# Adjacency kernel on 8 cores: the row list made by one-hot products instead of a scatter through DRAM

### What is the reference?

```python
# x (8192, 128) f32, adj (8192, 8192) f32: a diagonal, and one entry in 4096 beside it; the rest is 0
a_hat = adj + eye(8192)
dinv = sum(a_hat, axis=1) ** -0.5
a_norm = dinv[:, None] * a_hat * dinv[None, :]
support = x @ W.T + b
y = x + a_norm @ support
out = (y - mean(y)) / sqrt(var(y) + 1e-5)          # along the 128 features
```

### What was edited?

- The list in DRAM, its scatters, its early part and both ways of reading it back are gone. Seven windows of 8 tiles are ranked. A rank is split into a slot (rank & 127) and a group (rank >> 7); TensorE multiplies one-hot matrices of slots with one-hot matrices of groups that hold the node's number, and the sum over tiles is the list, in PSUM, in the layout that the gathers read.
- `slot_rank` permutes the slots: the ranks of a group lie spread over the partitions. Before, rank r lay on partition r.
- `BOUND` says which groups are closed after each window; if a window's nodes don't reach it, the next rank skips to it. The first gather waits for window 4, which is listed in batch 22.
- 13 groups run without branches, in the order 0 to 12; more groups go through a branch that isn't taken here. The ring for the rows holds 3 groups (before 2, and group 0 in places of its own).
- `table` is now the transposed slice alone (rows of 4096 B), and x stands ahead of the adjacency rows, in the first of four parts of 2080 columns (8320 B). Parts before had 8192 B and rows of `table` 4608 B.
- A streamed batch holds rows 2p and 2p+1 on partition p, 8 KB in one piece (before: rows p and p + 128).
- VectorE adds 6 of 8 column blocks for the own degrees, and TensorE counts the other 2 by a product with ones. ScalarE writes its unused output as bf16 to SBUF (before: to PSUM).
- The own block's products are spread over the first 8 groups (before: ahead of all groups).

```diff
+BOUND = (1, 3, 4, 6, 8, 9)
+GROUPS = 13
+FIRST_GATHER = 4
+GRING = 3
 # sync: the stream
-                             table[b * B * P:(b + 1) * B * P, 0:OWN].rearrange("(k p) i -> p k i", p=P))\
+                             own_t[b * B * P:(b + 1) * B * P].rearrange("(p k) i -> p k i", k=B))\
 # gpsimd
+            nc.gpsimd.iota(slot_rank[:], pattern=[[8, 2], [64, 2], [1, 8], [16, 4]], base=0, channel_multiplier=0)
-            for k in range(TILES):
...
-                pool.wait_ge(rank_ready, k // B + 1)
-                nc.gpsimd.indirect_dma_start(
-                    out=row_list, out_offset=bass.IndirectOffsetOnAxis(ap=rank_at[:, k:k + 1], axis=0),
-                    in_=row_entry[:, k], in_offset=None, bounds_check=last_listed, oob_is_err=False)\
-                  .then_inc(scattered, 16)
+            def gather(g):
+                pool.wait_ge(at_ready, max(window_of(g), FIRST_GATHER) + 1)
+                if g >= TRING:
+                    pool.wait_ge(multiplied, g - TRING + 1)
+                nc.gpsimd.indirect_dma_start(out=t_rows(g), ..., in_=own_t, ...)
                 for h in range(H):
+                    if g >= GRING:
+                        pool.wait_ge(v_summed, (g - GRING) * H + h + 1)
+                        pool.wait_ge(a_summed, (g - GRING) * H + h + 1)
+                        if h == 0:
+                            pool.wait_ge(x_turned, g - GRING + 1)
+                    nc.gpsimd.indirect_dma_start(out=a_part(g, h), ..., in_=rest[h], ...)
+            for g in range(GROUPS):
+                gather(g)
+                if g == GRING - 1:
+                    pool.wait_ge(own_deg_ready, 1)
+                    nc.gpsimd.tensor_tensor(own_dinv[:], own_deg[:], neg_half[:], ALU.pow).then_inc(own_dinv_ready, 1)
+                if g >= GRING:
+                    root(g - GRING)
 # vector, one window of 8 tiles
+                nc.vector.tensor_scalar(rank_slot[:], rank[:], P - 1, None, ALU.bitwise_and)
+                nc.vector.tensor_scalar(rank_group[:], rank[:], 7, None, ALU.arith_shift_right)
+                nc.vector.tensor_tensor(group_hot[:], group_no ... , rank_group ... , ALU.is_equal)
+                nc.vector.tensor_tensor(slot_hot[:], slot_rank ... , rank_slot ... , ALU.is_equal)
+                nc.vector.tensor_tensor(group_hot[:], group_hot[:], marked_no ... , ALU.mult)
+            def list_rows(w):
+                dve.wait_ge(indexed, w + 1)
+                nc.vector.tensor_tensor(row_sum[:], row_sum[:], ps_idx, ALU.add).then_inc(sum_ready, 1)
+                nc.vector.tensor_copy(row_at[:, new], row_sum[:, new]).then_inc(at_ready, 1)
 # tensor
+            def index_rows(w):
+                for t in range(WT):
+                    done = nc.tensor.matmul(ps_idx, slot_hot[:, t], group_hot[:, t], start=t == 0, stop=t == WT - 1)
+                done.then_inc(indexed, 1)
+            def count_columns(tile, tiles, last=False):
+                for r in tiles:
+                    done = nc.tensor.matmul(ps_own_deg[:, r:r + 1], tile[:, r * P:(r + 1) * P], one[:],
+                                            start=False, stop=last and r == tiles[-1])
```

More of the change, by code:

```diff
@@ L46 @@
 CRING = 4
-H = 4
[L48 to L52, removed]
-TRING = 4
[L54 to L58, removed]
+WT = 8
+W = TILES // WT
+WB = WT // B
+BOUND = (1, 3, 4, 6, 8, 9)
+GROUPS = 13
+ALL_GROUPS = TILES
+FIRST_GATHER = 4
+DVE_TILES = 6
+VC = DVE_TILES * P
+H = 4
+ROW = N + F
+PART = ROW // H
+START = (F,) + (0,) * (H - 1)
+V_COLS = (900,) + (960,) * (H - 1)
+GRING = 3
+TRING = 4
+EXTRA_AT = 6
 EPS = 1e-5
@@ L66, in build_program @@
     nc = bass.Bass("TRN2", target_bir_lowering=False)
-    rest = nc.dram_tensor("rest", [REST * H, HALF], F32, kind="ExternalInput").ap()
-    table = nc.dram_tensor("table", [REST + 1, TABLE], F32, kind="ExternalInput").ap()
+    own_t = nc.dram_tensor("own_t", [REST + 1, OWN], F32, kind="ExternalInput").ap()
+    rest = [nc.dram_tensor(f"rest{h}", [REST, PART], F32, kind="ExternalInput").ap() for h in range(H)]
     own_cols = nc.dram_tensor("own_cols", [OWN, OWN], F32, kind="ExternalInput").ap()
@@ L153, in build_program @@
         own_in = [sem(f"own_in{k}") for k in range(OWN_BATCHES)]
[L154 to L160, removed]
+        a_in = [sem(f"a_in{k}") for k in range(GRING * H)]
+        t_in = [sem(f"t_in{k}") for k in range(TRING)]
         pre_set = sem("pre_set")
@@ L189, in build_program @@
         own_dinv_ready = sem("own_dinv_ready")
+        own_scales = sem("own_scales")
         own_s_ready = sem("own_s_ready")
+        x_scaled = sem("x_scaled")
+        base_ready = sem("base_ready")
         x_turned = sem("x_turned")
@@ L245, in own_rows, with closed, window_of, extra_groups @@
             return ps_out[:, at:at + F]
-        def groups(eng, length, body, g=1):
-            if g < TILES:
-                with eng.If(length > g * P):
+        def closed(w):
+            return BOUND[w] if w < len(BOUND) else ALL_GROUPS
+        def window_of(g):
+            return next(w for w in range(W) if g < closed(w))
+        def extra_groups(eng, body, g=0, length=None):
+            if length is None:
+                eng.wait_ge(count_ready, 1)
+                length = eng.value_load(extra_count[0:1, 0:1])
+            if GROUPS + g < ALL_GROUPS:
+                with eng.If(length > (GROUPS + g) * P):
                     body(g)
[L252 to L256, removed]
+                    extra_groups(eng, body, g + 1, length)
         @block.sync
         def _(sp):
-            def load(b):
+            for b in range(BATCHES):
                 if b >= CRING:
@@ L308, in _ @@
               .then_inc(const_set, 1)
+            nc.gpsimd.iota(group_no[:], pattern=[[1, ALL_GROUPS]], base=0, channel_multiplier=0).then_inc(const_set, 1)
+            nc.gpsimd.iota(row_no[:], pattern=[[B * P, BATCHES], [1, B]], base=-REST, channel_multiplier=B,
+                           allow_small_or_imprecise_dtypes=True).then_inc(const_set, 1)
             pool.wait_ge(pre_set, 2)
+            nc.gpsimd.affine_select(out=before[:], in_=ones[:], compare_op=ALU.is_gt, fill=0.0, base=0,
+                                    pattern=[[1, P]], channel_multiplier=-1).then_inc(const_set, 1)
@@ L310, in _ @@
             nc.gpsimd.affine_select(out=ident[:], in_=ident[:], compare_op=ALU.not_equal, fill=1.0, base=0,
                                     pattern=[[-1, P]], channel_multiplier=1).then_inc(const_set, 1)
-            nc.gpsimd.affine_select(out=before[:], in_=ones[:], compare_op=ALU.is_gt, fill=0.0, base=0,
-                                    pattern=[[1, P]], channel_multiplier=-1).then_inc(const_set, 1)
-            for k in range((1 + GRING) * H // 2, (1 + GRING) * H):
+            for k in range(GRING * H):
@@ L384, in _ @@
-            length = list_length(pool)
-            pool.wait_ge(at_ready, 1 + H)
-            with pool.If(early_length < EARLY * P):
-                gather_table(0, table_at)
-                for g in range(1, EARLY):
-                    gather_next(g)
-            def group(g):
-                if g + GRING <= TILES:
-                    gather_next(g + GRING)
-                pool.wait_ge(deg_ready, g)
+            last_row = nc.gpsimd.to_reg(REST - 1)
+            last_t = nc.gpsimd.to_reg(REST)
@@ L396, in group, with root, extra_group @@
+            def root(g):
+                pool.wait_ge(deg_ready, g + 1)
                 nc.gpsimd.tensor_tensor(dinv[:, g:g + 1], deg[:, g:g + 1], neg_half[:, 0:1], ALU.pow)\
                   .then_inc(dinv_ready, 1)
-            groups(pool, length, group)
-            pool.wait_ge(last_deg_ready, 1)
-            nc.gpsimd.tensor_tensor(dinv[:, 0:1], deg[:, 0:1], neg_half[:, 0:1], ALU.pow).then_inc(last_dinv_ready, 1)
+            def extra_group(g):
+                if g == 0:
+                    pool.wait_ge(extra_set, 2)
+                else:
+                    pool.wait_ge(extra_done, g)
+                at = bass.IndirectOffsetOnAxis(ap=row_at[:, GROUPS + g:GROUPS + g + 1], axis=0)
+                nc.gpsimd.indirect_dma_start(out=extra_t, out_offset=None, in_=own_t, in_offset=at,
+                                             bounds_check=last_t, oob_is_err=False).then_inc(extra_in, 16)
+                for h in range(H):
+                    if h == H - 1:
+                        pool.wait_ge(extra_summed, g * H + H - 1)
+                    nc.gpsimd.indirect_dma_start(out=extra_a[h], out_offset=None, in_=rest[h], in_offset=at,
+                                                 bounds_check=last_row, oob_is_err=False).then_inc(extra_in, 16)
+                pool.wait_ge(extra_deg_ready, g + 1)
+                nc.gpsimd.tensor_tensor(extra_dinv[:], extra_deg[:], neg_half[:, 0:1], ALU.pow)\
+                  .then_inc(extra_dinv_ready, 1)
@@ new lines, in _ @@
+            pool.wait_ge(ring_zeroed, GRING * H)
+            for g in range(GROUPS):
[5 more added lines that the diff above has]
```

(136 more changed lines are left out.)

474 lines of the change are left out of this document (209 added, 265 removed).

### Where does the old version spend its time?

How to read it: one execution, slowest core, us unless ns; L and a number is a source line. 1 busy time by engine, 2 the same in 40 slices (tenths; PEclk the granted TensorE clock), 3 DMA queues, 4 the chain that set the end, 5 groups by cost and what they waited for, 6 DMA issues and landing times.

```text
span 358.1 us, 2865 instructions; the slowest of 8 cores (341.5 to 358.1 us)
## 1 busy us (share of the span) xinstructions
PE 97.6 (27%) x493; PEld 82.4 (23%) x493; DVE 175.4 (49%) x312; ACT 156.0 (44%) x255; POOL 187.0 (52%) x161
## 2 busy tenths in 40 slices
PE   0010110010110630015974325124043152351640
PEld 0000000000000630004964314224043042241420
DVE  0998879879789400127324343334343433434360
ACT  0899857657550100022424644254354442543620
POOL 9759896069888877781605534433434445200030
PEclk9999999999999999999995555565665555555685
DMA  6999999999999000599999999999999999996201
GB/s 156 322 279 306 319 297 323 326 320 321 311 312 292 10 2 2 151 303 327 323 335 332 337 332 337 338 319 342 327 336 339 329 334 338 309 331 259 105 14 46
DMA packets 22471, 96.15 MB, mean 268 GB/s; under 512 B 3773, under 2 KB 6077, under 8 KB 15933
## 3 DMA queue, kind: packets, MB, share of 16 engines
q0 software_dynamic: 11184, 60.22, 50.9%
q1 hardware_dynamic: 11260, 35.65, 31.9%
HBM read 96.89 MB, written 1.44 MB: 275 GB/s over the span
## 4 chain that ended last, share of the span: by engine, by line
DMA 59%; issue 15%; DVE 8%; PE 6%; ACT 6%; POOL 3%; SPq 1%; POOLq 1%; DVEq 0%; ACTq 0%
DMA a_ring<-rest,rest_at 37%; DMA c_ring<-table 16%; DMA own_block<-own_cols 6%; PE ps_out L699 5%; ACT ps_out L418 4%; DVE own_sum L474 3%; DVE parts L572 2%; POOL a_ring L353 2%; ACT a_ring L423 2%; PE ps_out L719 1%; SPq L270 1%; POOL own_dinv L382 0%; DVE base L567 0%; DVE own_sum L534 0%; DVE stats L610 0%
## 5 line engine op out<-in xcount | busy, mean ns | idle before, releaser
L333 POOL DMA_INDIRECT row_list<-own_support,rank_at x56 | 94.5, 1688 | 26.6 <-issue 13.5
L572 DVE TENSOR_REDUCE parts<-a_ring 128x1 f32<-128x960 f32 x52 | 59.4, 1151 | 73.0 <-DMA a_ring<-rest,rest_at 61.3
L353 POOL DMA_INDIRECT a_ring<-rest,rest_at x44 | 43.8, 995 | 85.1 <-ACT a_ring L432 71.4
L432 ACT ACTIVATE a_ring<-a_ring 128x1088 f32<-128x1088 f32 x52 | 57.6, 1108 | 32.0 <-DMA a_ring<-rest,rest_at 31.6
L699 PE MATMUL ps_out<-support,t_ring 128*128 128x128 f32 x192 | 43.0, 415 | 91.2 <-DVE support L593 91.2
L418 ACT ACTIVATE ps_out<-c_ring 128x1024 f32<-128x1024 f32 x55 | 55.9, 1016 | 24.5 <-DMA c_ring<-table 23.4
L474 DVE TENSOR_TENSOR own_sum<-own_sum,c_ring 128x2048 f32<-128x2048 f32 x27 | 61.9, 2293 | 9.3 <-DMA c_ring<-table 9.0
L699 PEld LDWEIGHTS ps_out<-support,t_ring 128*128 128x128 f32 x192 | 40.2, 318 | 93.7 <-issue 93.7
L432 ACT ACT_TABLE_LOAD x13 | 16.7, 1283 | 47.1 <-DMA a_ring<-rest,rest_at 35.1
L657 PE MATMUL ps_rank<-marks,before 128*128 128x2 bf16 x28 | 4.6, 163 | 92.7 <-DVE marks L478 92.7
L439 ACT COPY x_t<-ps_turn 128x128 f32<-128x128 f32 x13 | 3.5, 265 | 58.2 <-issue 33.0
(11 more groups left out here) (87 smaller groups left out, 155.7 us busy)
## 6 DMA issues: line engine op xcount, KB each, us to landing
c_ring<-table SPq DMA_DIRECT2D x28, 1024.0 KB
own_block<-own_cols SPq DMA_DIRECT2D x4, 1024.0 KB, 20.0
row_list<-own_support,rank_at POOLq DMA_INDIRECT x56
a_ring<-rest,rest_at POOLq DMA_INDIRECT x44, 26.7
base<-x_own SPq DMA_DIRECT2D x1, 512.0 KB, 21.3
out<-base SPq DMA_DIRECT2D x4, 128.0 KB, 1.9
row_list<-t_ring SPq DMA_DIRECT2D x1, 448.0 KB
t_ring<-row_list SPq DMA_DIRECT2D x1, 448.0 KB
```

Of the source, the lines that this page charges most:

```text
L333: nc.gpsimd.indirect_dma_start(out=row_list, out_offset=bass.IndirectOffsetOnAxis(ap=rank_at[:, k:k + 1], axis=0), in_=row_entry[:, k], in ...
L353: nc.gpsimd.indirect_dma_start(out=a_part(g, h), out_offset=None, in_=rest, in_offset=bass.IndirectOffsetOnAxis(ap=rest_at[:, h, g:g + 1], ...
L432: nc.scalar.activation(share, share, ACT.Copy, accum_out=parts[:, g, H + h:H + h + 1]).then_inc(done, 1)
L572: nc.vector.tensor_reduce(parts[:, g, h:h + 1], a_part(g, h)[:, 0:V_COLS], AX_X, ALU.add).then_inc(done, 1)
```

### What were the times without the change?

| | |
|---|---|
| time, median of 3 runs | 361.34 us (360.35 to 361.61) |
| span of the profiled execution, slowest core | 358.1 us (cores 341.5 to 358.1) |
| busy DVE / ACT / POOL / PE | 175.4 / 156.0 / 187.0 / 97.6 us |
| moved by DMA | 96.15 MB, mean 268 GB/s |
| row list: 56 indirect scatters on POOL | 94.5 us busy, mean 1688 ns |
| sums of the gathered parts on DVE, 52 | 59.4 us busy, mean 1151 ns |
| the same on ACT, 52 | 57.6 us busy, mean 1108 ns |
| additions for the own degrees on DVE | mean 2293 ns for two tiles of 1024 columns |

### What happened to the run time?

Change in run time: -8.8%.

The changed kernel takes 329.65 us (median of 5 runs, 327.95 to 329.88), beside 361.44 us for the kernel before: a ratio of 0.9119, 95% interval 0.9095 to 0.9142. The profiled execution's cores have spans of 320.3 to 326.4 us, where those of before had 341.5 to 358.1 us.

What follows compares the result with a forecast made beforehand. The prediction took transfers to bound the kernel where the change acts. Span: 358.1 - 25.6 - 5 - 2 = 325.5 us; with the measured median 3.2 above the span before, 328 us, range 318 to 341.

Steps and rivals of the forecast that it cites:

- the list's round trip through DRAM held the gathers back: Between stream and gathers, 116 to 160 us: DMA engines lose 29.6 us; removing scatters and round trip was to give -25.6.
- three groups queued beside the stream cover the hand-over, and 4 us come back as a new wait: Hand-over from stream to gathers: three early groups, about 40 us of transfer, cover it; some 4 of 29.6 us return.
- the kernel stays bound by its transfers, and the 20 us behind the last landing stay: Stream, gathers and end: transfers bind where the change acts; the rest of the span, with 20 us behind the last landing, stays.
- ranks spread over the partitions save 5 us: Last gathers, 322 to 337.7 us: spreading ranks over partitions evens the load and saves 5 of 7.2 us lost.
- rows of 8 KB in the stream save 2 us: In the stream: rows of 8 KB may save 2 us.
- New work has room beside the stream: In the stream: one-hot products and column counts fit; from 60 to 90 us PE is busy 3 of 30 us, DVE 25.6.
- the bytes stay those of before: All transfers of the kernel: the bytes moved stay about 96 MB.
- The strongest rival: Stream and gathers together: 25 MB at about 220 GB/s instead of 320, costing 35 us, giving 363 us; slower had chance 0.04.

### Why was the prediction right in its time and wrong in parts of its reasons?

Predicted were 328 us (318 to 341); measured 329.65, a ratio of 0.9119 (0.9095 to 0.9142) to the kernel before.

**The main cause, rightly named: the list's round trip through DRAM held the gathers back.** In the kernel before, the DMA engines of core 7 lost 29.6 us between 116 and 160 us, waiting for 56 scatters and the reading back of the list. After the change they lose none there (332 and 324 GB/s). In size it fits with a run that put a part of the wait back: with the first gather held until the own degrees were known, 18.9 us of idle DMA came back and the kernel took 12.4 us longer (ratio 0.9461). No run put the round trip itself back.

**The step "three groups queued beside the stream cover the hand-over, and 4 us come back as a new wait": wrong twice.** No idle time came back in the transfers, so the term was 4 us too small. And the early gathers weren't what brought the gain: with the first gather held until the whole list was known, the DMA engines lost 7.8 us on core 7 and the time was the same (ratio 0.911). The quick list is what counts. Early gathers have a price that the prediction put at nothing: they share the DMA engines with the own block, and the own degrees, with which the groups' work begins, came at 153.6 us with them and at 133.4 with the first gather held until the list was whole (core 7; 146.8 in the kernel before).

**The step "the kernel stays bound by its transfers, and the 20 us behind the last landing stay": the binding limit was another, and the 20 us stayed on most cores.** After the change ScalarE and VectorE never waited for a gathered part, where on core 7 they had waited 66.7 us (31.6 ahead of its sums, 35.1 ahead of the table loads before them) and 61.3 us before. The groups' chain over the engines sets the end. In the middle it goes over products, the next transpose, GpSimd's four part gathers, root and scaling, 11 to 13.5 us a group; at the end, with no gathers left, over products, transpose, support, bias, last sum, root and scaling, 8.1 to 8.7 us. Two runs show it. With a quarter of the row data of ten groups left out, 30 us of transfer, the kernel took only 6.0 us less (ratio 0.8952). With only TensorE's order changed in the last three groups, so that the next support is made ahead of the products, it took 4.8 us less (ratio 0.8986), though no transfer changed. Behind the last landing come 21 us on core 7, and 28 on core 2, the slowest, where the products of three groups are then still to come.

The transfers are close behind, though. The DMA share was 1.00 up to 290 us, so no quicker chain could have brought the same bytes in much before 301 us on core 7. With the 16 us from last landing to end that the two runs with waits for landings show there, that is 317 us, by estimate, beside a span of 322. So the prediction's limit was a few us off the real one, which is why its time came near. I read a DMA share of 1.00 as the bound, and never added up what a group costs on the engines. The Trainium skill, Perfetto Trace Analysis, section Identifying the Most-Contended Engine, says to judge DMA by the utilization of HBM, as the occupancy of 16 engines misleads. Here both were high from 160 to 290 us, a share of 1.00 and 332 GB/s, and both were the same in the kernel before, whose sums did wait.

**The term "ranks spread over the partitions save 5 us": no saving shows.** With the spread undone the ratio was 0.9136 (0.9086 to 0.9186), beside 0.9119. The uneven load did come back (DMA shares of 0.62, 0.51 and 0.28 over the last 12 us of landings on core 7); in a kernel that isn't waiting for landings it costs nothing that shows. In the kernel before the chain did wait for the last landing, so there the spread might have paid; that wasn't run.

**The term "rows of 8 KB in the stream save 2 us": not there.** The stream ran at 321 GB/s from 60 to 90 us on core 7, beside 319. Instead it lost 3.9 us from 30 to 60 us (share 0.87, before 0.99). "New work has room beside the stream" thus missed: busy shares fitted, the order of waits did not. Taking the counts off TensorE left most of the hole (0.81 with them, 0.86 without, core 2), so they aren't the main cause; the cause stays open.

**The term "the bytes stay those of before": 1.12 MB off.** The list's own traffic went, 3.4 us at 332 GB/s.

The sum came near because its misses cancel. An account of core 7's transfers, which doesn't say what each would be worth alone: 29.6 us for the gap, about 4 for the more even end of the transfers and 3.4 for the list's traffic off, 3.6 for the hole in the stream and 0.4 for the tail on, gives 358.1 - 37.0 + 4.0 = 325.1 us, beside a span of 322.0; the last 3 us I can't assign. The time fell by 31.8 us and not by core 7's 36.1, as it is that of the slowest core, and this is core 2 now. The strongest rival, stream and gathers at 220 GB/s together, didn't come: they ran at 308 to 332.

### What carries over to other kernels?

A DMA share of 1.00 says that transfers are queued, not that anybody waits for them. In a ring that refills as its buffers come free, a slow consumer behind full buffers looks just like a kernel bound by its transfers. Look at what ended the idle time ahead of the instructions that read the landed data: if it is never a DMA, cost the chain of one step over all engines, and shorten that. Do so with the next limit in mind: here the transfers lay only some 5 us behind the chain, by estimate. And look in the chain for work that only stands in front of it in an engine's order: here a root of 0.6 us waited 2.6 us for the issue of gathers whose data no sum waited for. And before a long wait in the transfers is filled, ask how much of it the consumer can take up, and whom the new transfers hold up, as what lies beyond that buys nothing.

A list that only a gather needs can be made where it is used: a product of one-hot matrices in PSUM (3.6 us a window on TensorE, 2.5 us for its matrices on VectorE, seven windows) replaced 94.5 us of scatters on GpSimd and the wait behind them.

### What did the runs show of the hardware?

- On core 7, streamed pieces of 8 KB a partition moved no faster than two of 4 KB: 321 and 319 GB/s (no run changed the length of the pieces alone). The Trainium skill, DMA: Bandwidth & Descriptors, section Where 436 GB/s comes from, gives about 358 GB/s as the HBM limit of a core, half of what its stack has for two cores. The long stretches here stayed below it, at 308 to 332. Over 4 us near the end (298 to 302 us) core 3 moved 404 GB/s, while core 2 had no transfer left; that is above the page's figure, and which cores share a stack no run shows.
- While gathers and stream shared the DMA engines, the own block's four transfers took 31.7 us from issue to landing on core 7 (median), and 20.0 us in the kernel before; the sum of both went at 332 GB/s.
- In the changed kernel the seventh step of the groups is 18.8 us long on core 7, between one of 13.5 and one of 12.8, and TensorE stood 4.8 us in it with nothing to wait for, VectorE 6.9. It holds a branch on a count that is read into a register and isn't taken for any group. No run here took the branch out. The Trainium skill, Runtime: NRT & Kernel Launch, section Instruction fetch mechanics, says that a jump to code outside the part fetched in advance stalls until it has been fetched, which would fit; it isn't shown.
- In the kernel before, whose groups ran under branches, ScalarE loaded its table 13 times ahead of its sums, 1.28 us each; in the changed kernel, without branches around the 13 groups, not once. No run here isolates the cause.
